# Splitting an expert weight in two halves across a stage boundary, with part of the next stage's operands made early

## What was changed

The loads and the split of W1 are cut by experts: experts 0 and 1 (READY = 2) are loaded first and split in the norm, experts 2 and 3 are loaded in the norm too and split at the start of the expert stage, where the tile that first needs one waits for it. Image 0's high and low parts are made in the norm, once the image is scaled; images 1 to 3 follow in the expert stage, image 1's high part ahead of the first gelu, the others behind the third and fourth gelu, and VectorE's low parts behind the gates. Gate weights, gate bias, identity, b1 and b2 are loaded in the norm. The unsplit W1 lies in the buffers of the hidden tiles and of the terms and sums of the expert stage. Moved lines of declarations are cut below.

```diff
@@ -733,7 +733,7 @@
 SETS = CH // CS
 
 
-def norm_phase(nc, io, xy, name, x1=None, loads=(), splits=()):
+def norm_phase(nc, io, xy, name, x1=None, loads=(), splits=(), later=(), ffn=None):
 
 
 
@@ -759,7 +759,9 @@
         ready, spread_in, mean_done, mean_copied, wide_full, cen_done, sq_done, var_done, rstd_done, norm_done = (sem(n) for n in (
             "ready", "spread_in", "mean_done", "mean_copied", "wide_full", "cen_done", "sq_done", "var_done", "rstd_done", "norm_done"))
         logs_done = sem("logs_done")
-        loaded, split_high = sem("loaded"), sem("split_high")
+        loaded, later_loaded, split_high = sem("loaded"), sem("later_loaded"), sem("split_high")
+        if ffn is not None:
+            zeros, x_high = sem("gate_zeros"), sem("xn_high")
         if x1 is not None:
             wb = [sb(f"wb{i}", [n, 2]) for i, (_, n) in enumerate(CT)]
             xr = [sb(f"x{i}", [n, B * L]) for i, (_, n) in enumerate(CT)]
@@ -810,6 +812,13 @@
                     for i, (c0, n) in enumerate(CT):
                         sp.dma_start(x1[b, c0:c0 + n, :], xr[i][:, b * L:(b + 1) * L]).then_inc(stored, DMA)
                 sp.wait_ge(stored, 2 * B * DMA)
+            for dst, src in later:
+                sp.dma_start(dst, src).then_inc(later_loaded, DMA)
+            if ffn is not None:
+                sp.wait_ge(zeros, 2)
+                for i, (c0, n) in enumerate(CT):
+                    sp.dma_start(ffn["gw"][i][:, 0:E], io["gate_w"][c0:c0 + n, :]).then_inc(later_loaded, DMA)
+                sp.wait_ge(later_loaded, (len(later) + 2) * DMA)
             if loads:
                 sp.wait_ge(loaded, len(loads) * DMA)
 
@@ -927,12 +936,18 @@
             else:
                 invert(0)
                 squares(1)
+            if ffn is not None:
+                split(0)
+                split(1)
+                act.wait_ge(norm_done, 1)
+                for i, (_, n) in enumerate(CT):
+                    nc.scalar.activation(ffn["xh"][i][0:n, 0:L].bitcast(F32R), image(i, 0), ACT.Copy).then_inc(x_high, 1)
             invert(1)
             if x1 is not None:
                 gelu(0)
                 gelu(1)
                 nc.scalar.preload_act_table_set("natural_log_exp_and_others")
-            for n in range(len(splits)):
+            for n in range(0 if ffn is None else 2, len(splits)):
                 split(n)
             if x1 is not None:
                 copy_mean(2)
@@ -947,11 +962,17 @@
             for n, (src, high, low) in enumerate(splits):
                 pool.wait_ge(split_high, n + 1)
                 nc.gpsimd.tensor_tensor(low.bitcast(F32R), src, high, ALU.subtract)
+                if ffn is not None and n == 1:
+                    pool.wait_ge(x_high, 1)
+                    nc.gpsimd.tensor_tensor(ffn["xl"][:, 0:L].bitcast(F32R), image(0, 0), ffn["xh"][0][:, 0:L], ALU.subtract)
 
         @block.vector
         def _(dve):
             nc.vector.memset(mean_w[:], 1.0 / C).then_inc(ready, 1)
             nc.vector.memset(eps[:], 1e-5).then_inc(ready, 1)
+            if ffn is not None:
+                for i in range(2):
+                    nc.vector.memset(ffn["gw"][i][:], 0.0).then_inc(zeros, 1)
 
             def centre(s):
                 for m in range(s * IMG, (s + 1) * IMG):
@@ -981,6 +1002,10 @@
             centre(0)
             centre(1)
             scale(0)
+            if ffn is not None:
+                n = CT[1][1]
+                dve.wait_ge(x_high, 2)
+                nc.vector.tensor_tensor(ffn["xh"][1][n:2 * n, 0:L].bitcast(F32R), image(1, 0), ffn["xh"][1][0:n, 0:L], ALU.subtract)
             scale(1)
             if x1 is not None:
                 residual()
...
@@ -1449,7 +1475,11 @@
             "w1l": [sb(f"w1l{i}", [128, E, HID]) for i in range(2)],
             "xh": [sb(f"xh{i}", [128, B * L]) for i in range(2)],
             "xl": sb("xl", [128, B * L]),
-            "w2": sb("w2", [128, E, HT, C])}
+            "w2": sb("w2", [128, E, HT, C]),
+            "hid": sb("hid", [128, 3, L]), "work": sb("work", [128, 3 * L]),
+            "gw": [sb(f"gw{i}", [n, 32]) for i, (_, n) in enumerate(CT)],
+            "gb": sb("gb", [128, E]), "ident": sb("ident", [128, 128]), "b1": sb("b1", [128, E, HT]),
+            "b2": [sb(f"b2_{i}", [128, E]) for i in range(2)]}
 
 
 def ffn_phase(nc, io, xy, x2, gates, ffn, out):
...
@@ -1480,24 +1507,25 @@
         gT = sb("gT", [128, 128])
 
         w1h, w1l, xh, xl, w2 = (ffn[n] for n in ("w1h", "w1l", "xh", "xl", "w2"))
-        b1 = sb("b1", [128, E, HT])
-        b2 = [sb(f"b2_{i}", [128, E]) for i in range(2)]
-        hid = [sb(f"hid{i}", [128, L]) for i in range(3)]
+        gw, gb, ident, b1, b2 = (ffn[n] for n in ("gw", "gb", "ident", "b1", "b2"))
+        hid = [ffn["hid"][:, i, :] for i in range(3)]
+        work = ffn["work"]
+        w1_rest = work[:].rearrange("p (i e h) -> p i e h", i=2, e=E - READY)
         gA = [sb(f"gA{i}", [128, L]) for i in range(2)]
         gB = [sb(f"gB{i}", [128, HALF]) for i in range(2)]
         xr = [sb("xrA", [128, L]), sb("xrB", [128, HALF])]
-        term = [sb("termA", [128, L]), sb("termB", [128, HALF])]
-        acc = [sb("accA", [128, L]), sb("accB", [128, HALF])]
+        term = [work[:, 0:L], work[:, L:L + HALF]]
+        acc = [work[:, L + HALF:2 * L + HALF], work[:, 2 * L + HALF:]]
         ph = ps("ph", [128, L])
         pA = [ps(f"pA{i}", [128, L]) for i in range(2)]
         pB = [ps(f"pB{i}", [128, HALF]) for i in range(2)]
         psc, pt, pT = pA[1], pB[0], pB[1]
-        gw_in, zeros, s_sc, sc_done, s_tok, tok_done, p_max, p_exp, g_done, s_T, T_done, g_stored = (sem(n) for n in (
-            "gate_w_loaded", "gate_zeros", "gate_scores", "scores_copied", "scores_by_token", "tokens_copied", "gate_max_done",
+        s_sc, sc_done, s_tok, tok_done, p_max, p_exp, g_done, s_T, T_done, g_stored = (sem(n) for n in (
+            "gate_scores", "scores_copied", "scores_by_token", "tokens_copied", "gate_max_done",
             "gate_exp", "gates_done", "gates_turned", "gates_copied", "gates_stored"))
         x_high, x_low, xB_low = sem("xn_high"), sem("xn_low"), sem("xn_low_second")
-        w_in, x_in, h_full, gelu_done, y_full, y_used, acc_done, stored = (sem(n) for n in (
-            "ffn_w_loaded", "x2_loaded", "hidden_full", "hidden_done", "expert_full", "expert_used",
+        w1_high, w1_low, x_in, h_full, gelu_done, y_full, y_used, acc_done, stored = (sem(n) for n in (
+            "w1_high", "w1_low", "x2_loaded", "hidden_full", "hidden_done", "expert_full", "expert_used",
             "acc_done", "out_stored"))
         g_in = [sem(f"gates_loaded{i}") for i in range(2)]
         block = ctx.enter_context(nc.Block())
@@ -1516,15 +1544,6 @@
 
         @block.sync
         def _(sp):
-            sp.wait_ge(zeros, 2)
-            for i, (c0, n) in enumerate(CT):
-                sp.dma_start(gw[i][:, 0:E], io["gate_w"][c0:c0 + n, :]).then_inc(gw_in, DMA)
-            sp.dma_start(gb[:], io["gate_b"].to_broadcast([128, E])).then_inc(gw_in, DMA)
-            sp.dma_start(ident[:], io["c_ident"]).then_inc(gw_in, DMA)
-            sp.dma_start(b1[:], io["b1"]).then_inc(w_in, DMA)
-            sp.dma_start(b2[0][:], io["b2"][0:128, :]).then_inc(w_in, DMA)
-            for v in halves(b2[1]):
-                sp.dma_start(v, io["b2"][128:C, :]).then_inc(w_in, DMA)
             sp.sem_inc(stored, ONE)
             sp.wait_ge(T_done, 1)
             sp.dma_start(gates.rearrange("b e (t p) -> (b e t) p", p=128), gT[:]).then_inc(g_stored, DMA)
...
@@ -1554,7 +1573,6 @@
         def _(pe):
             def scores():
 
-                pe.wait_ge(gw_in, 4 * DMA)
                 for s in range(CH // CS):
                     for i in range(2):
                         for g in range(CS):
@@ -1576,25 +1594,12 @@
 
             PARTS = [(w1h[0], xh[0]), (w1l[0], xh[0]), (w1h[0], xl), (w1l[0], xl), (w1h[1], xh[1]), (w1l[1], xh[1])]
 
-            def first_hidden(b):
-
-                for i, (w, x) in enumerate(PARTS):
-                    if i == 0:
-                        pe.wait_ge(x_high, 2 * b + 1)
-                    elif i == 2:
-                        pe.wait_ge(x_low, b + 1)
-                    elif i == 4:
-                        pe.wait_ge(xB_low, b + 1)
-                    for half in range(2):
-                        last = nc.tensor.matmul(ph[:, half * HALF:(half + 1) * HALF], w[:, 0, 0:128].bitcast(F32R),
-                                                x[:, bass.ds(b * L + half * HALF, HALF)].bitcast(F32R),
-                                                start=(i == 0), stop=(i == len(PARTS) - 1))
-                last.then_inc(h_full, 1)
-
             def hidden(b, n):
                 e, t = divmod(n, HT)
                 if n:
                     pe.wait_ge(gelu_done, b * NE + n)
+                if isinstance(b, int) and t == 0 and e >= READY:
+                    pe.wait_ge(w1_low, 2 * (e - READY + 1))
```

(83 more changed lines are left out.)

## The computation

```python
def _L1_ffn_ref(x, gate_w, gate_b, w1, b1, w2, b2):
    scores = jnp.einsum('bsd,de->bse', x, gate_w) + gate_b
    probs = jax.nn.softmax(scores, axis=-1)
    topk_vals, topk_idx = jax.lax.top_k(probs, TOP_K)      # TOP_K = 2 of 4
    mask = jnp.sum(jax.nn.one_hot(topk_idx, NUM_EXPERTS, dtype=probs.dtype), axis=-2)
    masked = probs * mask
    masked = masked / (jnp.sum(masked, axis=-1, keepdims=True) + 1e-09)
    h = jax.nn.gelu(jnp.einsum('bsd,edh->ebsh', x, w1) + b1[:, None, None, :], approximate=False)
    y = jnp.einsum('ebsh,ehd->ebsd', h, w2) + b2[:, None, None, :]
    return jnp.einsum('bse,ebsd->bsd', masked, y)

t = t + _L1_ffn_ref(_ln_t(t), gate_w, gate_b, w1, b1, w2, b2)   # w1: 4 x 192 x 768
```

## Where the time went without the edit

| | |
|---|---|
| time, median of 3 runs | 2565.43 us (2562.6 to 2571.97) |
| profiled execution, its own time | 2568.91 us |
| its span, first to last instruction | 2567.1 us |
| mean granted TensorE clock | 0.948 |
| busy: TensorE matmul | 2256.6 us (88%) |
| busy: VectorE | 1680.9 us (65%) |
| busy: GpSimd | 1288.5 us (50%) |
| busy: ScalarE | 1058.5 us (41%) |
| second norm, first to last instruction | 1948.7 to 1992.9 us |
| expert stage | from 1993.2 us to the end |

### Profiler output for the unedited kernel

How to read it: one execution, slowest core, us unless ns; L and a number is a source line. 1 busy time by engine, 2 the same in 40 slices (tenths; PEclk the granted TensorE clock), 3 DMA queues, 4 the chain that set the end, 5 groups by cost and what they waited for, 6 DMA issues and landing times. The chain is left out here.

```text
span 2567.1 us, 26838 instructions
## 1 busy us (share of the span) xinstructions
PE 2256.6 (88%) x9522; PEld 984.5 (38%) x9522; DVE 1680.9 (65%) x1276; ACT 1058.5 (41%) x1190; POOL 1288.5 (50%) x546
## 2 busy tenths in 40 slices
PE   7987899887899778997777589999986899999998
PEld 3432243332333223332221145454431455555554
DVE  4799999999999999999997635554553310111111
ACT  3455454445555445544442544454442321111121
POOL 0699999899998999989995000000001200000000
PEclk9999999989999999999999589999995899999999
DMA  3211112221111221111311342322313101010100
GB/s 87 49 44 42 33 42 48 47 56 33 42 35 42 57 51 42 34 41 33 71 37 28 85 97 50 91 56 68 82 42 102 40 25 49 25 49 25 49 25 12
DMA packets 43314, 126.06 MB, mean 49 GB/s; under 512 B 11240, under 2 KB 12200, under 8 KB 42792
## 3 DMA queue, kind: packets, MB, share of 16 engines
q1 hardware_dynamic: 43176, 124.32, 19.7%
HBM read 32.99 MB, written 9.50 MB: 17 GB/s over the span
## 5 line engine op out<-in xcount | busy, mean ns | idle before, releaser
L704 POOL TENSOR_TENSOR hc<-hst,bc 128x1024 f32<-128x1024 f32 x384 | 908.0, 2384 | 107.6 <-DVE hst L641 102.7
L641 DVE TENSOR_TENSOR_SCAN hst<-pda,dbu 128x1024 f32<-128x1024 f32 x384 | 875.5, 2280 | 5.9 <-DVE dbu L632 4.8
L495 ACT ACTIVATE pda<-pda,a_neg 128x1024 f32<-128x1024 f32 x384 | 416.1, 1086 | 432.6 <-PE pda L328 429.3
L632 DVE TENSOR_TENSOR dbu<-pdtu,bc 128x1024 f32<-128x1024 f32 x384 | 462.1, 1203 | 51.7 <-PE pdtu L315 51.2
L328 PE MATMUL pda<-pdt,sel 128*128 128x512 f32 x768 | 291.6, 462 | 112.2 <-DVE hst L641 111.3
L315 PE MATMUL pdtu<-pdu,sel 128*128 128x512 f32 x768 | 309.5, 485 | 61.5 <-DVE dbu L632 58.8
L356 PE MATMUL py<-hc,ssum 128*32 128x256 f32 x3072 | 345.2, 522 | 16.2 <-POOL hc L704 15.6
L1755 DVE SCALAR_TENSOR_TENSOR termA<-pA,b,gA 128x1024 f32<-128x1024 f32 x16 | 20.6, 1285 | 462.7 <-PE pB L1616 451.5
L1662 ACT ACTIVATE hid<-ph,b 128x1024 f32<-128x1024 f32 x96 | 106.9, 1113 | 440.5 <-PE ph L1600 440.5
L328 PEld LDWEIGHTS pda<-pdt,sel 128*128 128x128 f32 x768 | 119.7, 196 | 369.3 <-DVE hst L641 269.3
L302 PE MATMUL pz<-xy,wbc 128*128 (+1 forms) x480 | 221.7, 549 | 7.5 <-ACT bc L463 2.4
(11 more groups left out here) (224 smaller groups left out, 2440.1 us busy)
## 6 DMA issues: line engine op xcount, KB each, us to landing
pdt<-tH SPq DMA_DIRECT2D x48, 256.0 KB, 3.7
pdt<-tL SPq DMA_DIRECT2D x48, 256.0 KB, 4.3
pdu<-spW SPq DMA_DIRECT2D x48, 256.0 KB, 3.8
pdu<-spL SPq DMA_DIRECT2D x48, 256.0 KB, 4.3
stack<-hi SPq DMA_DIRECT2D x64, 128.0 KB, 2.4
stack<-lo SPq DMA_DIRECT2D x64, 128.0 KB, 2.4
gA<-gates_scratch SPq DMA_DIRECT2D x16, 512.0 KB, 4.2
udup<-xy SPq DMA_DIRECT2D x24, 256.0 KB, 4.7
```

The costliest lines, as they stand in the source:

```text
L495: nc.scalar.activation(pda[u % 2][:], pda[u % 2][:], ACT.Exp, scale=a_neg[:, g:g + 1]).then_inc(decay_done, 1)
L632: nc.vector.tensor_tensor(dbu[u % 3][:], pdtu[:], bc[:, k, 0, :], ALU.mult).then_inc(dbu_done, 1)
L641: nc.vector.tensor_tensor_scan(o(hst[u % NH_ST]), o(pda[u % 2]), o(dbu[u % 3]), 0.0, ALU.mult, ALU.add).then_inc(scan_done, 1)
L704: nc.gpsimd.tensor_tensor(hc[u % N_HC][:], hst[u % NH_ST][:], bc[:, k, 1, :], ALU.mult).then_inc(hc_done, 1)
```

## On the chip

New time over old: 0.9948, so faster.

| | before | changed |
|---|---|---|
| median of 9 runs | 2569.47 us (2562.6 to 2573.32) | 2554.14 us (2550.65 to 2560.07) |
| ratio | | 0.9948, 95% interval 0.9933 to 0.9963 |
| span of the profiled execution | 2567.1 us | 2548.8 us |
| mean granted TensorE clock | 0.948 | 0.952 |
| TensorE matmul busy | 2256.6 us | 2250.4 us |

The nine runs of before include the three shown above. The change makes the kernel 0.52% faster, which is 13.4 us of 2569.47 us by the ratio and 15.3 us by the medians; the interval runs from 9.5 to 17.2 us. The two spans differ by 18.3 us. The engines do nearly the same work, so most of the time came out of waits.

The account below looks back on a forecast made before the run. The prediction took the kernel to be held at the seam of second norm and expert stage by GpSimd's W1 split; 9.2 + 1.1 + 1.4 + 1.6 = 13.3 us gave 2552 us, range 2547 to 2558.

Parts of the forecast that it names:

- The end of the norm: End of the second norm: 9.2 us of the tail hold only GpSimd's W1 split; halving it gains 9.2 us.
- GpSimd's work in the norm: Second norm: about 6.7 us for half the W1 split plus 2.2 to 3.1 us for image 0's operand, ending around 1982.
- The moved work: Expert stage: the other half of W1's split isn't wanted until the thirteenth tile.
- Image 0's operand: Second norm: 2.2 to 3.1 us of GpSimd; VectorE's 3.1 us subtraction falls in its idle 4.45 us before the last scaling.
- The feared case: Norm and expert stage: ScalarE's early conversions and GpSimd and VectorE slowing each other outweigh the gain; time near 2569 us.
- TensorE's waits in the expert stage: Start of the expert stage: 1.1 us from waiting for the first operand and 1.4 us from the gate-score copy go.
- the start of TensorE: Start of the expert stage: TensorE began 1.4 us after GpSimd's end, 0.3 us of it stage change; 1.1 us go.
- the wait for the score copy: Expert stage: VectorE's four subtractions (12.51 us) held up the gate-score copy, costing TensorE 1.44 us; they now come later.
- The clock behind the first result: First result matmuls: 3.46 us instead of 1.88 at clock 0.50; with TensorE busier, most of 1.6 us comes back.

## Review

### Why the prediction was right in its sum, and where two of its terms were off

The forecast was 2552 us, from a sum of 13.3 us; measured were 2554.14 us and a ratio of 0.9948 (0.9933 to 0.9963), 13.4 us of 2569.47. In the traces, 15.4 us went between the start of the second norm and the end: 9.2 in the norm, 4.8 from there to the first result matmul, 1.4 behind it. The main cause is the end of the norm: GpSimd was the last engine there, and the stage boundary made all others wait for it. That the sum of 13.3 us and the 13.4 us of the ratio agree to 0.1 us is luck: the interval spans 9.5 to 17.2 us, one term of the sum was too small by 2.3 us in the traces, and another was no sure gain.

**The end of the norm (forecast 9.2 us): right.** Before, GpSimd's split of W1 ended at 1992.90 us and VectorE's last scaling at 1983.67. With half of the split moved on, the norm went from 44.5 to 35.3 us, in three traces of the changed code 35.2 to 35.3. With only the loads and the split of W1 cut in halves in the kernel before, the norm took 36.3 us and the kernel 0.9964 (0.9949 to 0.998) of its time; with the second half put back into the norm of the changed kernel, the norm took 41.5 us, and GpSimd ended 6.3 us behind VectorE. The margin was thinner than forecast: GpSimd's work in the norm was put at 6.7 us and 2.2 to 3.1 us more, and took 10.4 us. GpSimd ends only 0.8 us ahead of VectorE, so moving still more of the split away would give nothing.

**The moved work (forecast: the second half of W1's split isn't wanted before the thirteenth hidden tile): right.** The second half takes 7.2 us of GpSimd and 3.0 us of ScalarE in the expert stage, and TensorE didn't wait for it at the thirteenth tile. Image 0's operand took 3.3 us of GpSimd and 2.1 us of VectorE in the norm, inside their slack. The feared case, in which the added work lengthens both chains by more than is gained and the time is near 2569 us, did not come.

**TensorE's waits in the expert stage (forecast 1.1 + 1.4 = 2.5 us): too small in the traces.** Both waits went: the start of TensorE from 1.11 us into the stage to 0.04, the wait for the score copy from 1.44 us to none. But the stretch from the start of the stage to the first result matmul went from 18.3 to 13.5 us, 4.8 us in all; it was 19.3 us in the kernel before cut down to these two stages and 19.5 with only the small loads moved, and 14.4 and 14.6 in two more traces of the changed code. The sum had left out the wait of 0.38 us for GpSimd's low part inside the first hidden tile, and the clock: the first hidden tile ran all twelve matmuls at 1.2 GHz before and only the first seven in the first trace of the changed kernel. The other two traces ran all twelve at 1.2 GHz, so 0.9 to 1.1 us of the 4.8 are a matter of the clock in that one execution. An early operand alone did not shorten this stretch: with it, but with images 1 to 3 handled in the old order and W1's second half split there too, TensorE started 0.04 us into the stage and the stretch still took 18.4 to 19.7 us.

**The clock behind the first result (forecast: most of 1.6 us back by keeping TensorE busier, and all of it put in the sum): not sure, and its reason not shown.** The first result matmuls took 3.46 us before and 1.98 us in the changed kernel. But in a second trace of the same changed kernel they took 2.77 us with a mean granted clock of 0.64, and the rest of the run was 555.9 us instead of 554.2. With the whole split back in the norm and TensorE's stretch as busy as in the changed kernel they took 3.68 us. So the 1.6 us came back in two of three traces of the changed code, and not with the whole split put back: where the low clock falls varies between executions, and the forecast had no ground to count the whole as a gain. That a busier TensorE helps is neither shown nor refuted. In all seven traces in which TensorE waited for the first gelu or for the score copy, the clock fell a second time between the first hidden tile and the end of the first result; of the four without these waits, two had such a second fall. With only W1's loads and split cut in halves, where TensorE waited 1.68 us for the first gelu, the first result matmuls took 1.98 us, but there the low clock had fallen just ahead of them, at a mean of 0.70 over 5.1 us, and nothing came back. "TensorE: Matmul & The Clock Gate" of the Trainium skill (What's actually happening) says that the same kernel starts with a varying number of matmuls at the low clock from run to run. The traces show the like at the start of the expert stage, with seven in one execution of the changed kernel and twelve in another.

**What stays open: the worth of the order.** With the old order put back (conversions ahead of the first gelu, subtractions ahead of the score copy) three traces had 608.7 to 611.0 us from the start of the norm to the end, the changed kernel 603.0 to 605.5 in three. The ranges don't overlap, and the traces show where the time went: 1.6 to 2.7 us of waiting for the first gelu, 0.4 to 2.0 us for the score copy, and a low clock behind these waits. Yet the medians of the whole kernels were level (2553.62 against 2554.45 us when timed beside each other), and with the stages ahead of the norm left out they were 638.65 against 637.0. The start of the norm moved between 1942.5 and 1957.9 us over eight traces, which can hide 5 us in a median; that it did was not shown. The traces put the order at 5.6 us (mean 609.8 less mean 604.2), the times at anything from nothing to 4 us. The same scatter bounds the two experiments on the W1 halves. The halves alone gained 9.3 us by the ratio, and the changed kernel with the whole split back in the norm still gained 10.8 (0.9958), together more than the 13.4 of the whole change; both intervals overlap the changed kernel's. So the times show that the halves gain, and how the gain divides between the stages is shown by the traces alone.

### What to carry to other kernels

At a boundary where all engines must finish, list the time at which each one ends, and move work away only from the last, until the next one is last: here that gave 9.2 us and left GpSimd 0.8 us ahead of VectorE. Order an engine's queue by who waits first: work for images 1 to 3 stood ahead of a copy that image 0 needed, 4 to 6 us in the traces. Don't count a stretch at the low clock as a gain before several traces show that it stays away. When stages far ahead scatter by more than the expected effect, cut each trace at the points that the change can move, and repeat traces as well as times.

### What the runs showed of the hardware

VectorE's subtraction of 64 x 1024 from two inputs in SBUF took 1.16 us with GpSimd idle (three in 3.49 us) and 3.1 us beside GpSimd's subtractions (four in 12.51 us); GpSimd's own, 128 x 1024, went from 2.4 to 3.3 us beside one of VectorE's. "SBUF — State Buffer" of the Trainium skill (Who interferes with whom) says that a VectorE instruction with two SBUF inputs contends with a GpSimd instruction that reads SBUF. The trace agrees in kind. VectorE's scaling, with one input in PSUM, took 4.61 us for four instructions whether GpSimd was busy beside it or not.

Behind the start of the expert stage the granted clock stayed at 0.50 for 3.1 us in one execution of the changed kernel and for 5.3 us in another, with the same code, and with TensorE idle for 4.96 us before both. Matmuls of 512 columns began every 0.43 us at 1.2 GHz and every 0.23 us at 2.4 GHz.
